# x and the query, key and value weights in fp16 parts; group sums moved ahead of the row sums

**Profiler page.** One profiled execution on the slowest core, in us unless ns is written; L12 is line 12 of the kernel. 1 busy time (PEld: TensorE's weight loads), 2 busy tenths in 40 slices (PEclk: granted clock), 3 DMA queues, 4 the chain that ended last, 5 costly groups with the idle time before them and its releaser, 6 DMA issues.

```text
span 1030.2 us, 20699 instructions
## 1 busy us (share of the span) xinstructions
PE 997.9 (97%) x8826; PEld 770.8 (75%) x8826; DVE 679.9 (66%) x1095; ACT 494.3 (48%) x869; POOL 284.8 (28%) x145
## 2 busy tenths in 40 slices
PE   7999999999999899989999999999999999999998
PEld 6778888888998777767887444444446999999987
DVE  7545445454363588886997999999987665565601
ACT  3465555341123354442224877877799434444410
POOL 3100000000041222224323566566566222222200
PEclk9999999999999999999999999999999999999999
DMA  9333211016205522326415333342344545636431
GB/s 275 124 129 117 93 52 52 22 46 222 63 1 210 169 73 84 103 73 215 124 56 231 117 120 119 106 133 99 128 133 131 206 155 170 195 128 206 153 109 47
DMA packets 73966, 128.50 MB, mean 125 GB/s; under 512 B 5841, under 2 KB 43729, under 8 KB 73617
## 3 DMA queue, kind: packets, MB, share of 16 engines
q1 hardware_dynamic: 73872, 127.16, 37.5%
HBM read 97.52 MB, written 29.36 MB: 123 GB/s over the span
## 4 chain that ended last, share of the span: by engine, by line
PE 79%; DVE 13%; ACT 3%; DMA 2%; issue 2%; SPq 1%; POOL 0%; DVEq 0%; POOLq 0%
PE pj L861 22%; PE pj L810 21%; PE pj L450 16%; PE pj L637 10%; PE tr L420 6%; PE sc L527 1%; DVE wb L1660 1%; DVE gsum L1657 1%; PE sc L504 1%; DMA ctxnat<-in_ctx 1%; DMA wnat<-in_L_attn_w_qkv 1%; DVE gscale L1658 1%; DVE xd L1705 1%; PE sc L437 1%; DVE sm L1567 1%
## 5 line engine op out<-in xcount | busy, mean ns | idle before, releaser
L861 PE MATMUL pj<-ternP,hsplit 128*128 128x256 bf16 x2048 | 228.1, 273 | 0.3 <-issue 0.3
L861 PEld LDWEIGHTS pj<-ternP,hsplit 128*128 128x128 f16 x2048 | 199.1, 98 | 23.2 <-issue 0.5
L375 POOL TENSOR_TENSOR wb<-wb,gscale 128x1024 bf16<-128x1024 bf16 x64 | 124.1, 1938 | 295.2 <-DVE wb L1662 295.2
L637 PE MATMUL pj<-owt,ot_hi 128*128 128x256 f16 x1024 | 171.1, 274 | 3.5 <-DVE xd L1705 3.3
L450 PE MATMUL pj<-xt_hi,wboth 128*128 128x512 f32 x512 | 159.4, 404 | 1.6 <-DVE wboth L1428 1.6
L810 PE MATMUL pj<-xf_lo,ternP 128*128 128x512 f16 x512 | 155.0, 379 | 0.0
L810 PE MATMUL pj<-xf_hi,ternP 128*128 128x512 f16 x512 | 154.9, 379 | 0.0
L637 PE MATMUL pj<-owt,ot_lo 128*128 128x256 f16 x512 | 140.2, 274 | 0.0
L1261 ACT ACTIVATE turned<-tr,up 128x128 bf16<-128x128 bf16 x256 | 69.3, 382 | 99.6 <-PE tr L420 99.6
L637 PEld LDWEIGHTS pj<-owt,ot_hi 128*128 128x128 f16 x1024 | 99.5, 98 | 16.2 <-DVE xd L1705 3.2
L1657 DVE TENSOR_REDUCE gsum<-wb 128x16 f32<-128x1024 bf16 x64 | 77.6, 1212 | 48.2 <-ACT wb L1246 48.0
(11 more groups left out here) (162 smaller groups left out, 1403.4 us busy)
## 6 DMA issues: line engine op xcount, KB each, us to landing
wf<-in_L_ffn_W_fc SPq DMA_DIRECT2D x32, 512.0 KB, 4.0
ternary_kept<-turned SPq DMA_DIRECT2D x64, 256.0 KB, 2.0
ternP<-ternary_kept SPq DMA_DIRECT2D x64, 256.0 KB, 2.9
wf<-in_L_ffn_W_proj SPq DMA_DIRECT2D x32, 512.0 KB, 4.8
xs<-in_x SPq DMA_DIRECT2D x8, 512.0 KB, 10.1
wnat<-in_L_xattn_Wq SPq DMA_DIRECT2D x8, 512.0 KB, 3.4
scan<-in_L_xattn_Wout SPq DMA_DIRECT2D x8, 512.0 KB, 5.7
scan<-in_L_attn_w_fc SPq DMA_DIRECT2D x8, 512.0 KB, 5.0
```

The source lines that it names most:

```text
L375: nc.gpsimd.tensor_tensor(part, part, gscale[u][:, :].unsqueeze(2).to_broadcast([P, GR, GROUP]), ALU.mult).then_inc(tern_ready, 1)
L637: last = nc.tensor.matmul(part, ot[op][:, k, i * P:(i + 1) * P], owt[pair][:, :, wp, k, :], start=(k == 0 and op == wp and i % 2 == 0), st ...
L861: last = nc.tensor.matmul(pj[s][n][:, (i % 2) * WIDE:(i % 2 + 1) * WIDE], hsplit[:, blk, part, i * P:(i + 1) * P], ternP[c // 2 % 2][:, :, ...
```

**Timings so far.**

| | before |
|---|---|
| median of 3 runs | 1033.94 us |
| profiled execution | 1031.94 us |
| its span | 1030.2 us |
| TensorE busy | 997.9 us (97%) |
| VectorE busy | 679.9 us (66%) |
| ScalarE busy | 494.3 us (48%) |
| GpSimd busy | 284.8 us (28%) |
| granted TensorE clock | 0.998 |

**Reference program.**

```python
x = x + cross_attention(layernorm(x), ctx, Wq, Wkv_expand, Wout)   # 16 heads of 64, causal, 64 queries, 64 keys used
x = x + self_attention(layernorm(x), w_qkv, b_qkv, w_fc, b_fc)     # 16 query heads, one key/value head, causal
w1, w2 = ternary(W_fc), ternary(W_proj)                            # groups of 64: round(w / mean|w|) * mean|w|
h = square(relu(x_normalised @ w1.T))                              # x_normalised = layernorm(x)
x = x + rms_norm(h) @ w2.T
```

**Patch.** x and these weights are held as two fp16 parts. x is multiplied by 1024 with its inverse deviation. A block of the cross attention's query weights gets a power of two per row: ScalarE squares and sums each row (`weight_row_squares`), VectorE turns the exponent of the sum into a scale and its inverse (`weight_power`), ScalarE multiplies the block in place (`weight_rows_up`), and only then TensorE transposes it. The self attention's weights share one power of two, from nine more scans of the kind that the output weights had; each block is scaled in place and then rounded, two passes of ScalarE where there was one. The inverse scales ride on the copies out of PSUM. At the start the key products move ahead of the first weight transposes. In a self round the group sums of the ternary quantisation move up, from behind the values to ahead of the row sums.

```diff
-        xt = [at("xt_hi", XT, [P, KD, T], F32R), at("xt_lo", XT + 32768, [P, KD, T], F32R)]
+        xt = [at("xt_hi", XT, [P, KD, T], F16), at("xt_lo", XT + 16384, [P, KD, T], F16)]
...
-        wboth = at("wboth", WB + 4096, [P, 2, 2, KD, P], F32R)
+        wboth = at("wboth", WB + 4096, [P, 2, 2, KD, P], F16)
...
         def scans_in(t):
-            return range(3 * (t - 1), min(3 * t, 2 * NB))
+            return range(4 * (t - 1), 4 * t if t < NB - 2 else SUMS) if t < NB - 1 else ()
...
             tile_transposes(0, 3)
-            pe.wait_ge(wnat_in, 16)
+            project(1, [k_[:, 0] for k_ in kvt], ct, range(KC), KC)
+            weight_rows_scaled(0)
             weight_group(0)
             weight_group(1)
             half = groups_made()
-            project(1, [k_[:, 0] for k_ in kvt], ct, range(KC), KC)
...
             def next_weights(t):
-                pe.wait_ge(wnat_in, t * 16 + 32)
+                if t < NB - 1:
+                    weight_rows_scaled(t + 1)
+                else:
+                    pe.wait_ge(wnat_in, 16 * NB + 16)
                 weight_group(0)
...
+            def weight_row_squares(t):
+                act.wait_ge(wnat_in, 16 * t + 16)
+                nc.scalar.activation(junk[:, :, :], wnat[:, :, :], ACT.Square,
+                                     accum_out=rowsq[:, t:t + 1]).then_inc(row_squared, 1)
+            def weight_rows_up(t):
+                act.wait_ge(row_scaled, t + 1)
+                nc.scalar.activation(wnat[:, :, :], wnat[:, :, :], ACT.Copy,
+                                     scale=q_scale[:, t, 0:1]).then_inc(w_scaled, 1)
...
             def cross_round(t, u, attend):                      # ScalarE
                 kv_weight_high()
                 if attend:
                     take_probs()
+                if t < NB - 1:
+                    weight_row_squares(t + 1)
                 exponentials(0, t - 1)
...
                     row_squares(wvnat, NB)
                 if t < NB - 1:
+                    weight_rows_up(t + 1)
                     weight_high(1 - u, 0)
                     weight_high(1 - u, 1)
...
-                take_projection(u, qT, q_ready)
+                take_projection(u, qT, q_ready, q_scale[:, t, 1:2])
                 for i in scans_in(t):
                     scan_square(i)
                 take_projection(1 - u, kT, k_ready)
...
             def natural_high(u, n):
                 act.wait_ge(wnat_in, n * 16 + 16)
-                nc.scalar.activation(wt[u][0][:, :, :], wnat[:, :, :], ACT.Copy).then_inc(w_hi, 1)
+                scaled_high(wt[u][0], wnat, n - (2 * NB - 2))
+
+            def scaled_high(high, nat, n):
+                nc.scalar.activation(nat[:, :, :], nat[:, :, :], ACT.Copy,
+                                     scale=qkv_scale[:, 0:1]).then_inc(nat_scaled, 1)
+                act.wait_ge(nat_scaled, n)
+                nc.scalar.activation(high[:, :, :], nat[:, :, :], ACT.Copy).then_inc(w_hi, 1)
...
-                dve.wait_ge(scan_done, 2 * NB)
+                dve.wait_ge(scan_done, SUMS)
...
             def self_round(t, u, attend):                       # VectorE
                 mask_scores(1, t - 1)
                 shift_scores(1, t - 1)
+                group_sums(t - 1)
                 if attend:
                     banks.skip(2)
                 scale_probs(1, t - 1)
...
-                quantise(t - 1, 1 - u, True)
+                quantise(t - 1, 1 - u, True, summed=True)
```

More of the change, by code:

```diff
@@ L168, in perceiver_layer @@
         scan = [at(f"scan{u}", OT + 40960 + 4096 * u, [P, D], F32) for u in range(SCANS)]
-        scanned = at("scanned", CONST + 3776, [P, 2 * NB], F32)
-        largest = at("largest", CONST + 3840, [P, 2], F32)
+        SUMS = 3 * NB + 1
+        scanned = at("scanned", XT + 32768, [P, SUMS], F32)
+        rowsq = at("rowsq", XT + 32896, [P, NB], F32)
+        rowfield = at("rowfield", XT + 32928, [P, 2], I32)
+        q_scale = at("q_scale", XT + 32960, [P, NB, 2], F32)
+        qkv_scale = at("qkv_scale", XT + 33024, [P, 2], F32)
+        rowexpo = at("rowexpo", XT + 33056, [P, 1], I32)
+        junk = at("junk", XT + 36864, [P, KD, P], F32)
+        largest = at("largest", CONST + 3840, [P, 4], F32)
         each = at("each", CONST + 3872, [P, 2 * NB], F32)
-        expo2 = at("expo2", CONST + 3936, [P, 2], I32)
+        expo2 = at("expo2", CONST + 3936, [P, 4], I32)
         field = at("field", CONST + 3968, [P, 2], I32)
         powers = at("powers", CONST + 4000, [P, 8], F32)
-        sums = at("sums", CONST + 4032, [P, 2], F32)
+        sums = at("sums", CONST + 4032, [P, 4], F32)
         power_of = at("power_of", CONST + 4064, [P, 2], I32)
@@ L200, in perceiver_layer @@
         bias_wide = at("bias_wide", CX, [P, D], F32)
-        swt = [at("swt_hi", CX + 4096, [P, KD, P], F32R), at("swt_lo", CX + 8192, [P, KD, P], F32R)]
+        swt = [at("swt_hi", CX + 4096, [P, KD, P], F16), at("swt_lo", CX + 8192, [P, KD, P], F16)]
         swnat = at("swnat", CX + 12288, [P, KD, P], F32)
@@ L257, in perceiver_layer @@
         w_hi = sem("w_hi")
+        nat_scaled = sem("nat_scaled")
+        row_squared, row_scaled, w_scaled = sem("row_squared"), sem("row_scaled"), sem("w_scaled")
         kv_hi = sem("kv_hi")
@@ L348, in split_low @@
                 pool.wait_ge(w_hi, n)
-                nc.gpsimd.tensor_tensor(parts[1][:, :, :], nat[:, :, :], parts[0][:, :, :].bitcast(F32),
+                nc.gpsimd.tensor_tensor(parts[1][:, :, :], nat[:, :, :], parts[0][:, :, :],
                                         ALU.subtract).then_inc(w_split, 1)
@@ L422, in transpose_group, with weight_rows_scaled @@
                 return b, n
+            def weight_rows_scaled(t):
+                pe.wait_ge(w_scaled, t + 1)
             def bound_sums(width, n):
@@ L568, in _ @@
             project(0, wt[0], xt, (7,), KD, (0,))
-            pe.wait_ge(wnat_in, 32)
+            weight_rows_scaled(1)
             weight_group(0)
@@ L625, in _ @@
                 if t == NB - 2:
-                    bound_sums(2, 2)
+                    bound_sums(3, 2)
             def output_products(pair, half, n, k):
@@ L920, in load_scan @@
                 wait_if(sp, scan_done, i - SCANS + 1)
-                load_w(scan[i % SCANS][:, :], rows_of(wout if i < NB else wfc, i % NB), scan_in[i % SCANS])
+                into, done = scan[i % SCANS], scan_in[i % SCANS]
+                if i < 2 * NB:
+                    load_w(into[:, :], rows_of(wout if i < NB else wfc, i % NB), done)
+                elif i < 3 * NB:
+                    load_w(into[:, :], wqkv[cols(i - 2 * NB), 0:D], done)
+                else:
+                    load_w(into[:, :].rearrange("p (k n) -> p k n", n=P), cols_of(wqkv, NB), done)
             for t in range(1, NB):
@@ L1101, in copy_group, with take_projection @@
                 nc.scalar.activation(dst, src_of(bank_view(tr[b])), ACT.Copy).then_inc(tr_free[b], 1)
-            def take_projection(s, dst, done, bias=None):
+            def take_projection(s, dst, done, scale=1.0, bias=None):
                 proj.add()
@@ L1108, in take_projection @@
                     if bias is None:
-                        last = nc.scalar.activation(o, pj[s][n][:, :], ACT.Copy)
+                        last = nc.scalar.activation(o, pj[s][n][:, :], ACT.Copy, scale=scale)
                     else:
-                        last = nc.scalar.activation(o, pj[s][n][:, :], ACT.Identity, bias=bias)
+                        last = nc.scalar.activation(o, pj[s][n][:, :], ACT.Identity, bias=bias, scale=scale)
                 last.then_inc(done, 1)
+            def weight_row_squares(t):
[6 more added lines that the diff above has]
+                                     scale=q_scale[:, t, 0:1]).then_inc(w_scaled, 1)
             def weight_high(u, g):
@@ L1181, in _ @@
             kv_weight_high()
+            weight_row_squares(0)
             deviations(0, 2)
@@ L1184, in _ @@
             norm(0, (2, 3))
+            weight_rows_up(0)
             weight_high(0, 0)
@@ L1188, in _ @@
             deviations(0, 3)
-            norm(0, (5, 6, 7))
+            norm(0, (5,))
+            weight_row_squares(1)
+            norm(0, (6,))
+            weight_rows_up(1)
+            norm(0, (7,))
             weight_high(1, 0)
@@ L1192, in _ @@
             take_projection(1, kT, k_ready)
-            take_projection(0, qT, q_ready)
+            take_projection(0, qT, q_ready, q_scale[:, 0, 1:2])
             def cross_round(t, u, attend):
@@ L1286, in output_projection @@
                     act.wait_ge(swnat_in, 16)
-                    nc.scalar.activation(swt[0][:, :, :], swnat[:, :, :], ACT.Copy).then_inc(w_hi, 1)
+                    scaled_high(swt[0], swnat, 1)
                     natural_high(0, 2 * NB)
@@ L1324, in _ @@
                 nc.scalar.activation(kT[0:HD, n * BANK:(n + 1) * BANK], pj[1][n][0:HD, :], ACT.Identity,
```

(49 more changed lines are left out.)

**Predicted.** TensorE, busy for 97% of the span, was taken to set the pace. About 8 us gained in the self part and about 6 us lost in the cross part left about 2 us gained: 1032 us, range 1024 to 1040.

**Effect.** The kernel needs nearly the same time, 0.24% more.

The changed kernel takes 1036.22 us (median of 20 runs, 1033.48 to 1038.22). In the same series the kernel before took 1034.11 us (20 runs). The ratio is 1.0024, with a 95% interval of 1.0014 to 1.0033. The time lies inside the range of the prediction, but it moved the other way than the 2 us that were forecast: small, and beyond its interval.

A forecast was written before the change was run, and what follows sets the result against it.

The forecast's parts named there:

- what a wait costs: TensorE, first cross round and round 6: waits for ScalarE's scaling and the added scans cost 4.4 us and some 2.4 us.
- a loss of 4.4 us in the first cross round: First cross round: transposes wait for scaled query weights, key products move behind them, and a fourth scan follows; 4.4 us lost.
- 2.4 us in the sixth: Cross round 6: five scans where there was one, ahead of the key and value copies, stall it some 2.4 us.
- The two delays: First cross round: transposes begin near 64 us instead of 58.55 us; a fourth scan takes about 1.04 us.
- The gain in the self rounds: Self rounds and key and value block: TensorE's faster products reach the end, 8 us gained, 0.8 us per self round.
- the key and value block: Key and value block: the faster products gain 1.2 us.
- a stall: Self rounds: half a microsecond gained out of a 1.67 us stall.
- The loss at the start: Start-up chain: two squares and two scalings cost 2.5 us.
- The fourth scan: Cross rounds: nine more scans ahead of key and value copies; rounds 2 to 5 lose most of their 0.8 us each.
- a sum in a hole of VectorE: Self rounds: the 1.21 us group sum fits VectorE's 1.12 us idle for the exponentials, so TensorE's pace reaches the end.
- The rival that the prediction named: Self rounds: VectorE's chain leaves half of the 8 us; scans cost 1 us every round; 1038 us; 0.26 for slower.

**Why the prediction was wrong.**

It forecast 2 us faster; the kernel became 2.1 us slower (1036.22 against 1034.11 us, ratio 1.0024).

**The main cause of the outcome.** The fp16 products, together with the moved group sums, are worth 13 us, and the work that derives and applies the powers of two gives that back and 2 us more, since ScalarE does it ahead of copies and transposes that TensorE waits for. With fixed powers of two, and so without the squares, the scaling passes and the nine scans, the kernel took 1020.8 us (the kernel before 1033.97 us in that series). With the nine scans alone left out it took 1029.14 us, and with sixteen older row squares moved out of the way of the first scaled block 1030.08 us. In the profiled executions 13.3 us of the difference between fixed and derived powers lie between the first context product and the scores of the seventh cross round, and 2.0 us between the first output product and the scores of the second self round.

**The step that failed: what a wait costs.** The prediction priced TensorE's new waits by their own length (a loss of 4.4 us in the first cross round, 2.4 us in the sixth) and put the granted clock behind them at nothing. From scores to scores the first cross round took 29.30 us instead of 23.08 us, a loss of 6.2 us. After the 5.85 us wait TensorE ran at a granted clock of 0.50 until about 70 us. With fifty transposes that nobody reads put into that wait the clock stayed at 1.00 and the round took 27.20 us: 4.1 us were the wait, about as forecast, and 2.1 us the clock. (The two delays that the prediction names for this round, transposes near 64 us instead of 58.55 us and a scan of 1.04 us, come to 6.5 us; how they make 4.4 us it does not say.) After waits of 0.6 and 2.2 us at the end of the sixth round the clock was at 0.50 again around 194 to 196 us. That round took 25.89 us, and 24.21 us in an execution whose clock stayed up, another 1.7 us. Together they are 3.8 us. The kernel with the idle transposes took 1032.47 us, a ratio of 0.9998 to the kernel before: without the low clock in the first cross round the change is about even. By the ratios that is 2.7 us, more than half of the 4.1 us between the forecast and the result. The Trainium skill, "TensorE: Matmul & The Clock Gate", section "HAM oscillation — how this bites in real kernels", describes a kernel whose matmuls wait for DMA between bursts and start each burst at the low clock. The trace agrees behind the 5.85 us wait: granted clock 0.50, and 1.00 in the same round of the kernel before.

**The gain in the self rounds was overcounted.** It was put at 0.8 us for each of eight rounds, 1.2 us for the key and value block and 0.5 us for a stall. The steady rounds were right, 14.39 us instead of 15.28 us, and so was the key and value block, with 1.2 us. From the second self round's end to the last scores the change gained 6.1 us. The first two rounds lost instead of gaining. The first took 14.46 us instead of 12.78 us: two ScalarE passes instead of one stand between a weight block's load and its use, and TensorE waited 1.49 us for the block. With fixed powers, and one pass, the round took 12.57 us. The second took 1.05 us longer, at a granted clock of 0.89 (over 15 us) behind a wait of 2.90 us; what the clock cost there was not measured apart. From the first output product to the first hidden product 4.7 us were left of the forecast 8.

**The loss at the start was overestimated.** It was put at 2.5 us for two squares and two scalings. From the first context product to the thirty query products that end the start it took 22.11 us instead of 21.53 us, 0.6 us more.

**What held.** The fourth scan ate the gain of rounds 2 to 5, as said: they took 22.40 us instead of 22.53 us, and 21.65 us with three scans a round. The moved group sums were needed, but only with the faster products: moved alone in the kernel before they gave 1033.67 us, put back in the changed kernel they gave 1041.42 us. That a sum in a hole of VectorE shortens a round was not the reason, since the rounds took 15.28 us with the sums moved alone, too. Put back in the changed kernel, they made TensorE wait 4.23 us for VectorE in the second self round, against 2.90 us there with the sums moved and 2.5 us in the kernel before: VectorE falls behind once TensorE is faster. A scale of sixteen elements per row that ran beside a GpSimd pass took it 2.13 us there, and 0.17 us with the sums moved.

**The rival that the prediction named** was that VectorE holds the faster products back in the self rounds and the scans cost 1 us a round, for 1038 us. The scans came near it with 0.75 us. Its mechanism in the self rounds is refuted by the steady rounds, which reached 14.39 us; that 3.3 of the 8 us were missing, near its half, comes from the first two rounds.

**What to carry to other kernels.**

A faster matmul type must not be paid for with passes ahead of the tensor engine's next operand: look where the scaling lands in the other engine's list, and put it into that engine's idle time one stage earlier. When an engine's wait grows, read the granted clock of the stretch behind it as well, because that cost 2.1 us here on top of a wait of 5.85 us. And a move that frees time on an engine that does not set the pace brought nothing measurable here (1033.67 us) until the other engine became faster; then it was worth 5 us.

**What was not expected of the hardware.**

The 4-byte type costs 0.015 us per 512-column product in the unbroken stretch (0.236 against 0.221 us) and somewhat more where products alternate with transposes and small matmuls: a self round of 48 products fell by 0.89 us, 0.0185 us per product. Two products behind such a switch took 0.70 to 0.74 us in the kernel before and mostly 0.59 to 0.61 us in the changed one. The weight load, 188 ns in the 4-byte type and 99 ns in fp16, may be what shows there; that was not tried. The Trainium skill, "TensorE: Matmul & The Clock Gate", section "Wait — 56ns, not 53.3ns?", gives 215.7 ns between 512-column matmuls at the full clock. The two-byte products of the hidden stage agree with 6.91 / 32 = 0.216 us.

Half of TensorE's speed was lost for 4 us behind a wait of 5.85 us and again behind shorter ones, and a wait's length alone does not tell when. In the sixth round, with the same instructions and waits, three of four profiled executions lost the clock (25.88 or 25.89 us) and one kept it (24.21 us). The kernel with fixed powers lost it in the first cross round behind a wait of 1.81 us:

```profile
63.93 0.73 PE L462 MATMUL pj<-ct_hi,kvt_hi 128*128 128x512 f32 x2 [1.81 <-ACT qT L1130]
...
66.44 1.20 PE L462 MATMUL pj<-ct_hi,kvt_hi 128*128 128x512 f32 x2
```

The kernel before kept it behind 2.5 us in the second self round. It does not keep it always either: over its executions in the later series the mean granted clock went from 0.992 to 0.998. What decides it stays open.

A VectorE instruction of sixteen elements per row, 0.17 us elsewhere, lasted up to 2.32 us in the kernel before when it began beside a GpSimd pass over 128x1024 elements.
